# The order of all five programs within an iteration, written out step by step

### What does this kernel compute?

```python
h = layer_norm(x @ fc0_w + fc0_b, ln0_g, ln0_b)            # 64 x 64 pixels, 32 channels
for i in range(4):
    x_ft = rfft2(h)                                         # only 24 x 12 modes are kept
    out_ft[:, :, :12, :12]  = einsum('bixy,ioxy->boxy', x_ft[:, :, :12, :12],  w1[i])
    out_ft[:, :, -12:, :12] = einsum('bixy,ioxy->boxy', x_ft[:, :, -12:, :12], w2[i])
    h = irfft2(out_ft) + einsum('bchw,oc->bohw', h, conv_w[i]) + conv_b[i]
    h = layer_norm(h, ln_g[i], ln_b[i])                     # over channels
    if i < 3: h = gelu(h)
h = gelu(gelu(h @ fc1_w + fc1_b) @ fc2_w + fc2_b) @ fc3_w + fc3_b
```

### What does the change do?

The tables give way to one branch for each step, in each program, and so places change. On TensorE a mode product's halves stand apart: one before and one after the variance sums in steps 0 and 7, one in step 1 and one in step 2; the last `forward_y` moves to the head of step 4. The mode products' PSUM banks are swapped, and their waits with them. ScalarE, VectorE and GpSimd take their operations in another order: GpSimd computes the root before `low_h`, VectorE has `deviation` before `normalize` in step 0 and after `mix_low` in step 2. The sync engine's loads and stores trade places in steps 0 and 2 to 6. Iterations beyond the forward transform (`g > FORWARD`) keep their order. The core of the diff, with TensorE's block in full:

```diff
-        return inv_ps[f % 2][:, f // 2 * KX * NV * QI:(f // 2 + 1) * KX * NV * QI]
+        return inv_ps[1 - f % 2][:, f // 2 * KX * NV * QI:(f // 2 + 1) * KX * NV * QI]
...
-    TURN_AT = {4: 0, 5: 1, 6: 2}
-
-    MIX_AT = {(0, 0): ((1, 0),), (0, 1): ((1, 1),), (1, 0): ((2, 0),), (1, 1): ((2, 1),)}
-    FIRST_MIX_AT = NCH - 1
-    FORWARD_Y_AT = {(2, 0): 0, (2, 1): 1, (3, 0): 2, (3, 1): 3}
-    TAKE_Y_AT = {2: ((), (0,)), 3: ((1,), (2, 3))}
-    FORWARD_W_AT = 4
-    VARY_AT = {5: 0, 6: 1}
-    INVERSE_AT = {(5, 1): (0,), (6, 0): (1,), (6, 1): (2, 3)}
-    TAKE_INVERSE_AT, LAST_TAKE_AT = {5: (0,), 6: (1, 2)}, {6: (0, 1, 2, 3)}
-    TAKE_INVERSE_FIRST_AT = {7: (3,)}
+
+    LAST_TAKE_AT = {6: (0, 1, 2, 3)}
     LAST_INVERSE_AT = {(6, 0): (0, 1), (6, 1): (2, 3)}
...
-                    pe.wait_ge(s["inv_half"], D_FILLS * (g + 3 - nq + 1) - 1)
+                    pe.wait_ge(s["inv_half"], D_FILLS * (g + 3 - nq) + 2)
+            if (n, half) == (MIX_FILLS - 1, 0) and has_inverse(g + 3):
+
+                pe.wait_ge(s["inv_half"], D_FILLS * (g + 3 - nq) + 3)
...
+                elif t == 0:
+                    if following:
+                        convolve(g + 1, t)
+                        conv_modes(g + 1, t)
+                    if mixed_late:
+                        mix(g - 2, 1, 0)
+                    if g >= 0:
+                        add_var(g, NCH - 1)
+                    if mixed_late:
+                        mix(g - 2, 1, 1)
+                elif t == 1:
+                    if following:
+                        convolve(g + 1, t)
+                        conv_modes(g + 1, t)
+                    if mixed_late:
+                        mix(g - 2, 2, 0)
+                    if following:
+                        add_var(g + 1, t - 1)
+                elif t == 2:
+                    if following:
+                        convolve(g + 1, t)
+                        conv_modes(g + 1, t)
+                    if mixed_late:
+                        mix(g - 2, 2, 1)
+                    if forward:
+                        forward_y(g - 1, 0)
+                    if forward:
+                        forward_y(g - 1, 1)
+                    if following:
+                        add_var(g + 1, t - 1)
+                elif t == 3:
+                    if following:
+                        convolve(g + 1, t)
+                        conv_modes(g + 1, t)
+                    if forward:
+                        forward_y(g - 1, 2)
+                    if following:
+                        add_var(g + 1, t - 1)
+                elif t == 4:
+                    if forward:
+                        forward_y(g - 1, 3)
+                    if following:
+                        convolve(g + 1, t)
+                        conv_modes(g + 1, t)
+                    if following:
+                        add_var(g + 1, t - 1)
+                    if forward:
+                        forward_w(g - 1)
+                elif t == 5:
+                    if following:
+                        convolve(g + 1, t)
+                        conv_modes(g + 1, t)
+                    if following:
+                        add_var(g + 1, t - 1)
+                    if forward:
+                        vary(g - 1, 0)
+                    if inverse:
+                        inverse_w(g + 2, 0)
+                elif t == 6:
+                    if following:
+                        convolve(g + 1, t)
+                        conv_modes(g + 1, t)
+                    if following:
+                        add_var(g + 1, t - 1)
+                    if forward:
+                        vary(g - 1, 1)
+                    if inverse:
+                        inverse_w(g + 2, 1)
+                    if inverse:
+                        inverse_w(g + 2, 2)
+                    if inverse:
+                        inverse_w(g + 2, 3)
+                elif t == 7:
+                    if following:
+                        convolve(g + 1, t)
+                        conv_modes(g + 1, t)
+                    if mixed_now:
+                        mix(g - 1, 0, 0)
+                    if following:
+                        add_var(g + 1, t - 1)
+                    if mixed_now:
+                        mix(g - 1, 0, 1)
...
```

More of the change, by code:

```diff
@@ L264, in takes @@
     def takes(g, t):
-        return (TAKE_INVERSE_AT if g <= FORWARD else LAST_TAKE_AT).get(t, ()) if has_inverse(g + 2) else ()
-    def first_takes(g, t):
-        return TAKE_INVERSE_FIRST_AT.get(t, ()) if g <= FORWARD and has_inverse(g + 2) else ()
+        return LAST_TAKE_AT.get(t, ()) if has_inverse(g + 2) else ()
     def inverses(g, t, late):
-        return (INVERSE_AT if g <= FORWARD else LAST_INVERSE_AT).get((t, late), ()) if has_inverse(g + 2) else ()
+        return LAST_INVERSE_AT.get((t, late), ()) if has_inverse(g + 2) else ()
     def has_last_modes(g):
@@ L339, in load_weights @@
         def load_weights(layer, piece):
+            if layer > 1 and piece == 0:
+                sp.wait_ge(s["mix_done"], MIX_FILLS * nq * (layer - 1))
             n = MODES * CH // WEIGHT_PIECES
@@ L429, in sp_program @@
             for t in range(NCH):
[L430 to L435, removed]
+                layer, quad = divmod(g - 2, nq)
+                modes = has_forward(g - 2)
+                forward = has_forward(g - 1)
+                following = g + 1 < SLOTS
@@ L682, in pe_program @@
         pe.wait_ge(s["fc0_ready"], 1)
[L684 to L700, removed]
         for g in range(-1, SLOTS):
@@ L704, in pe_program @@
             for t in range(NCH):
[L705 to L713, removed]
+                forward = has_forward(g - 1)
+                inverse = has_inverse(g + 2)
+                mixed_late = has_forward(g - 2) and not has_last_modes(g - 2)
@@ L850, in act_program @@
                         take_spectra(g - 1, 0)
+                    if forward:
                         take_spectra(g - 1, 1)
[L852 to L855, removed]
+                elif t == 5:
+                    if g >= 0:
+                        gelu(g, t)
+                    if following:
+                        square(g + 1, t)
+                    if forward:
+                        take_variants(g - 1, 0)
+                    if g >= 0:
+                        high_h(g, t)
+                elif t == 6:
+                    if inverse:
+                        half_high(g + 2, 0)
+                    if forward:
+                        take_variants(g - 1, 1)
+                    if inverse:
+                        half_high(g + 2, 1)
+                    if g >= 0:
+                        gelu(g, t)
+                    if following:
+                        square(g + 1, t)
+                    if g >= 0:
+                        high_h(g, t)
+                elif t == 7:
+                    if inverse:
+                        half_high(g + 2, 2)
+                    if inverse:
+                        half_high(g + 2, 3)
+                    if g >= 0:
+                        gelu(g, t)
+                    if g >= 0:
+                        high_h(g, t)
+                    if following:
+                        square(g + 1, t)
@@ L1047, in dve_program @@
             for t in range(NCH):
-                for f in first_takes(g, t):
-                    half_low(g + 2, f)
-                if g >= 0:
+                forward = has_forward(g - 1)
+                inverse = has_inverse(g + 2)
+                mixed_late = has_forward(g - 2) and not has_last_modes(g - 2)
+                if g >= HEAD_FROM:
                     normalize(g, t)
-                if following:
-                    deviation(g + 1, t)
-                if g >= HEAD_FROM:
+                    if following:
+                        deviation(g + 1, t)
@@ L1055, in dve_program @@
                     last_state(g, t)
[L1056 to L1070, removed]
+                    if t % HALF_NCH == 0:
+                        root_ops(g, t, range(2))
+                    if following:
+                        late_square(g + 1, t)
+                    for f in takes(g, t):
+                        half_low(g + 2, f)
+                elif t == 0:
+                    if following:
+                        deviation(g + 1, t)
+                    if g >= 0:
+                        normalize(g, t)
+                    if (g, t) != (0, 0):
+                        root_ops(g, t, range(2))
+                elif t == 1:
+                    if g >= 0:
+                        normalize(g, t)
+                    if following:
+                        deviation(g + 1, t)
+                elif t == 2:
+                    if g >= 0:
+                        normalize(g, t)
+                    if mixed_late:
+                        mix_low(g - 2, 0)
+                    if mixed_late:
+                        mix_low(g - 2, 1)
+                    if following:
+                        deviation(g + 1, t)
```

(62 more changed lines are left out.)

170 lines of the change are left out of this document (155 added, 15 removed).

### What did one profiled run look like?

How to read it: one execution, slowest core, us unless ns; L and a number is a source line. 1 busy time by engine, 2 the same in 40 slices (tenths; PEclk the granted TensorE clock), 3 DMA queues, 4 the chain that set the end, 5 groups by cost and what they waited for, 6 DMA issues and landing times.

```text
span 1088.7 us, 31168 instructions; the slowest of 8 cores (1078.5 to 1088.7 us)
## 1 busy us (share of the span) xinstructions
PE 908.1 (83%) x12993; PEld 593.1 (54%) x12993; DVE 599.3 (55%) x1129; ACT 598.4 (55%) x1058; POOL 524.2 (48%) x762
## 2 busy tenths in 40 slices
PE   6467987998798899789988987989789596996878
PEld 2134665776676677667767774333212154555743
DVE  4746555664656665556656655545311576366356
ACT  2446556665665666566657665747578162641230
POOL 5895367763477844577634353545520251330020
PEclk9856599999988999888989998999889555555588
DMA  4658679768977877886677674444442200000000
GB/s 105 180 127 136 165 164 154 150 132 165 158 173 130 145 165 176 167 154 144 137 137 154 133 141 118 116 116 117 118 118 61 57 2 0 2 1 1 1 0 10
DMA packets 216154, 120.58 MB, mean 111 GB/s; under 512 B 183421, under 2 KB 184749, under 8 KB 216015
## 3 DMA queue, kind: packets, MB, share of 16 engines
q1 hardware_dynamic: 216015, 118.60, 52.1%
HBM read 61.52 MB, written 10.89 MB: 67 GB/s over the span
## 4 chain that ended last, share of the span: by engine, by line
PE 38%; ACT 11%; DVE 11%; SPq 11%; DMA 11%; issue 9%; POOL 8%; ACTq 0%; DVEq 0%; POOLq 0%
PE bank L203 13%; DMA scale<-rstd_dram 5%; SPq L412 4%; PE bank L1411 4%; DVE dev L906 3%; ACT dev L752 3%; POOL hidden L1153 3%; DMA rstd_dram<-rstd 3%; PE bank L642 3%; SPq L351 3%; SPq L388 2%; DMA spec_dram<-stage 2%; PE bank L506 2%; PE bank L604 2%; ACT squares L741 2%
## 5 line engine op out<-in xcount | busy, mean ns | idle before, releaser
L1153 POOL TENSOR_TENSOR hidden<-dev,hidden 128x512 f16<-128x512 f32 x160 | 192.3, 1204 | 218.9 <-ACT hidden L758 217.0
L752 ACT ACTIVATE dev<-dev,shift,gain 128x512 f32<-128x512 f32 x136 | 110.6, 813 | 173.1 <-DVE dev L906 170.3
L906 DVE TENSOR_TENSOR dev<-dev,scale 128x512 f32<-128x512 f32 x160 | 136.5, 853 | 105.4 <-DMA scale<-rstd_dram 104.7
L898 DVE TENSOR_SCALAR dev<-bank,bias 128x512 f32<-128x512 f32 x160 | 119.5, 747 | 106.6 <-PE bank L203 105.9
L741 ACT ACTIVATE squares<-dev 128x512 f32<-128x512 f32 x144 | 89.5, 621 | 53.2 <-DVE dev L898 53.2
L203 PE MATMUL bank<-inv_y,half_inv 104*128 104x256 f16 x768 | 115.6, 291 | 2.9 <-issue 2.9
L203 PEld LDWEIGHTS bank<-inv_y,half_inv 104*128 104x128 f16 x768 | 98.0, 147 | 35.7 <-issue 11.4
L506 PE MATMUL bank<-squares,mean_sel 128*32 128x64 f32 x2560 | 78.7, 248 | 46.2 <-ACT squares L741 42.5
L203 PE MATMUL bank<-hidden,conv_w 128*128 128x512 f16 x384 | 113.8, 408 | 0.8 <-DVE dev L898 0.8
L203 PE MATMUL bank<-fwd_y,rows 128*128 128x52 f16 x1536 | 102.3, 228 | 2.1 <-DMA rows<-hidden 1.7
L604 PE MATMUL bank<-variants,mix_w 128*32 128x16 f32 x4992 | 61.3, 188 | 49.9 <-issue 38.2
(11 more groups left out here) (279 smaller groups left out, 1560.3 us busy)
## 6 DMA issues: line engine op xcount, KB each, us to landing
scale<-rstd_dram SPq DMA_DIRECT2D x160, 256.0 KB, 3.9
mix_w<-in_mix_w SPq DMA_DIRECT2D x16, 624.0 KB, 5.6
mix_w<-hidden SPq DMA_DIRECT2D x132, 64.0 KB, 2.0
rstd_dram<-rstd SPq DMA_DIRECT2D x160, 32.0 KB
spec_dram<-stage SPq DMA_DIRECT2D x32, 156.0 KB, 3.8
mixed<-spec_dram SPq DMA_DIRECT2D x16, 312.0 KB, 3.4
variants<-hidden SPq DMA_DIRECT2D x60, 64.0 KB, 2.0
rows<-hidden SPq DMA_TRANSPOSE x128
```

The costliest lines, as they stand in the source:

```text
L752: act.activation(chunk, chunk, ACT.Gelu if 1 <= P < LAYERS else ACT.Identity, bias=shift[:, P:P + 1], scale=gain[:, P:P + 1]).then_inc(s[" ...
L898: dve.tensor_scalar(dev_chunk(g, t), conv_bank(g, t)[:], 1 / W_SCALE, bias[:, P:P + 1], ALU.mult, ALU.add).then_inc(s["dev_ready"], 1)
L906: dve.tensor_tensor(d, d, scale[n % SCALES][:], ALU.mult).then_inc(s["normed"], 1)
L1153: pool.tensor_tensor(state[:, QCOLS + t * CHUNK:QCOLS + (t + 1) * CHUNK], dev_chunk(g, t), state[:, t * CHUNK:(t + 1) * CHUNK], ALU.subtra ...
```

### How long did it take before?

| | before |
|---|---|
| time, median of 3 | 1090.97 us (1088.94 to 1092.81) |
| profiled execution | 1090.47 us |
| its span on the slowest core, core 6 | 1088.7 us |
| TensorE (PE) busy | 908.1 us, 83% |
| VectorE (DVE) busy | 599.3 us, 55% |
| ScalarE (ACT) busy | 598.4 us, 55% |
| GpSimd (POOL) busy | 524.2 us, 48% |

### Faster or slower?

Change in run time: -2.6%.

| | before | after |
|---|---|---|
| time, median | 1091.89 us (4 runs, 1088.94 to 1093.38) | 1063.21 us (4 runs, 1061.01 to 1066.51) |
| span of the profiled execution | 1088.7 us (core 6) | 1059.0 us (core 1) |
| TensorE busy | 908.1 us | 899.7 us |

The ratio is 0.9743, 95% interval 0.9709 to 0.9777: 28.7 us faster, where 19 were forecast. The instructions are the same 31168. In a few runs the cores of one die took some per cent longer at a lower granted clock; ratios, and the means over cores further down, leave those runs out.

What follows compares the result with a forecast made beforehand. The prediction took TensorE to bound the kernel where the change acts, with 58.6 us idle between 150 and 680 us. Savings of 26 us and a 7 us charge gave 1091 - 26 + 7 = 1072 us, between 1044 and 1092.

Steps and rivals of the forecast that it cites:

- This chain runs beside TensorE, so I count nothing.: GpSimd starts the root ahead of the low state; the scale arrives some 1.5 us earlier twice an iteration, counted as nothing.
- 11 us from the mode product's halves: Half a mode product between convolution and variance sums in the first two steps takes 11 of 15.6 us waiting off.
- 9 us from the swapped banks: First mode product asks only for the first three low halves, the last one later: 9 of 11.3 us saved.
- 6 us from thinning the tiny matmuls: Spreading mode-product halves among other TensorE work thins the densest run of tiny matmuls: 6 of 31.7 us idle saved.
- 7 us of new waits: Charge for VectorE taking mixed modes before the third deviation and ScalarE variants and inverse modes before the seventh GELU.
- The way to the other side: In-order takes delay the deviation and the convolution's bank: one more microsecond TensorE idle per iteration, about 1107 us; slower 0.16.

### Why was the prediction right in the total and wrong in the cause?

The main cause of the measured outcome, 1091.89 to 1063.21 us, is GpSimd's order. In the kernel before, the ten GpSimd steps of the root (1/sqrt of the variances) stood behind the low state of the same step; the low state waits for ScalarE's high state, and so for a normalization with an earlier root's scale. The change puts the root first. With this exchange undone in the changed kernel it took 1090.67 us, all of the gain lost; with GpSimd's program changed alone the kernel took 1074.11 us (ratio 0.9825), 18.1 of 28.7 us. The exchange by itself is worth 10.8 us; the rest needs the weight parts out of the root's way and the sync engine's new order behind it. With GpSimd and the sync engine changed and nothing else it took 1069.86 us, 22.4 us less.

- **"This chain runs beside TensorE, so I count nothing."** This is the step that failed. I saw the root starting sooner and gave it 0 us, because TensorE was 83% busy. GpSimd and the sync engine changed alone gave 22.4 us (1069.86 us). The chain was no side line: GpSimd and the queue, with ScalarE and VectorE between, fed themselves through the low state. VectorE's wait for scales shows it: 48.5 us before and 18.5 us with these two changed (70 to 650 us, mean of eight cores). TensorE's idle time in 28 half iterations fell from 69.2 to 56.8 us with it, though its wait for squares did not shrink (24.2 us, 19.1 before). Its busy time fell too, from 453.9 to 445.1 us, at a granted clock of 0.945 instead of 0.916; why the clock rose is not shown.
- **11 us from the mode product's halves that cover the wait for squares.** The wait did fall, from 19.1 to 8.3 us with TensorE's program changed alone, and the kernel took 1087.53 us, ratio 0.9953. So the term's size was right and its worth was not: what went from squares came back as a wait for transposed rows, from 1.7 to 16.4 us. Covering this wait only carried TensorE to the next late input.
- **9 us from the swapped banks.** Changed alone, with the wait for the low halves split, they gave a ratio of 0.9980 (0.9952 to 1.0008): the wait for low halves fell from 10.5 to 3.9 us and the one for squares rose from 19.1 to 35.1 us. The reading of the change was off by one, too: the first product now asks for two low halves, where it had asked for three, and the last product asks for the third.
- **6 us from thinning the tiny matmuls.** The gaps with no releaser in the mode products didn't fall: 34.3 us before and 39.7 us after, between 70 and 650 us. Where they stand goes by the count of matmuls and not by what lies around them (last section).
- **7 us of new waits** as a charge: VectorE's wait for the mixed modes grew from 24.7 to 41.5 us, and TensorE met new waits of 7.3 us for the low half of the forward transform in the changed kernel, one of them alone 4.4 us. The way to the other side, one more microsecond of TensorE idle in each of 16 iterations, didn't come.

So the sum of 1072 us came within 9 us of the measured 1063 by luck, as it was made of the wrong terms. TensorE's wait for squares falls from 22.5 to 3.1 us in the changed kernel (mean of eight cores) and its mode products wait for low halves no more; but with GpSimd's exchange undone the first is still only 8.8 us and the second still gone, and the kernel is no faster than before. The chain that ended last had pointed there at the start: sync queue, DMA, GpSimd, VectorE and ScalarE held 52% of it, TensorE 38%.

The Trainium skill, on its page Perfetto Trace Analysis, section Optimization Strategy, tells one to take the busiest engine's gaps and find which instruction releases them, then to make that dependency start sooner or complete faster. The trace agrees only in part: the releaser named was ScalarE's square, but most of the gain came while the wait for it stayed (24.2 us with GpSimd and the sync engine changed, 19.1 before), from the place of GpSimd's low state, several links back.

What stays open: the shares. They depend on what else is changed. The sync engine's order alone gives nothing (0.9999), on top of the exchange 4 us of the cores' mean span, and on top of GpSimd's whole program 7 us; the orders of ScalarE and VectorE may add 4 us more (1060.1 to 1055.7 us, with a spread of about 3 us between runs), TensorE's nothing (1055.7 and 1056.5 us). The circle of root, store, scale, normalization and low state was closed in a third of the turns of the kernel before at most (the normalization waited for its scale in 73 of 240); in the others another engine's order held a link. And 1.7 us less root delay in each of 28 half iterations, 47 us in all, gave only 22.3 us there. So it was the limit for part of the turns, not for all. That undoing the exchange takes back everything says that the gain needs it, as the changed orders close the loop more often (199 of 240 turns) than the old ones did. How much of the gain is TensorE's faster clock, and what raised it, is open too.

### What carries over to other kernels?

Before a wait of the busiest engine is priced, follow its releaser back until the chain meets an instruction that waits for the same chain's earlier turn: such a circle can set the pace even where every engine in it is half idle, as here. Then look for an instruction in it that stands, in its engine's program, behind another that it doesn't need; exchanging the two cost nothing here. Check as well that nothing long stands right ahead of it in its new place, as the 2.4 us weight part did. A wait that a new order covers on the busiest engine is worth nothing until the time of the next late input is known.

### What did the runs show of the hardware?

TensorE's gaps without a releaser stand at fixed counts. On the eight cores of the kernel before there are 193 such gaps, each over 0.15 us, in front of mode-product matmuls, and they stand at only 29 places if TensorE's matmuls are counted from the start: 725, 853, 1360, 1487, 2120 and so on, each within 4 of a multiple of 126.5 from the first. Of the 33 such gaps in front of other matmuls 31 fit that spacing too. The changed kernel has 215 gaps at 31 places, and 23 of these are places of before to within one matmul, though TensorE's order is another. So they fall by how many matmuls have gone by, and moving work about did not thin them. What TensorE does there no run tells. Their length does change with other engines' orders: 31.5 us before, 22.8 with GpSimd and the sync engine changed, 19.7 with the banks swapped (70 to 650 us, mean of eight cores).

A long GpSimd step can hold a short VectorE step. VectorE's step ahead of the root usually takes 0.20 us. With the exchange alone it started 38 times while GpSimd ran its 2.4 us weight part (eight cores, whole program), and each time it ended 0.05 to 0.06 us after that part ended, so that it took up to 2.29 us.

Idle time of TensorE and its granted clock (the mean share of full speed) do not move together in one way. With the four other engines changed and TensorE not, the 28 half iterations took 500.8 us, with 445.3 us busy and 55.5 us idle at a granted clock of 0.947; with TensorE changed too, also 500.8 us, but 455.0 us busy and 45.8 us idle at 0.931. TensorE's new order took 9.7 us of idle time out, and the same instructions were busy 9.7 us longer. But against the kernel before (453.9 us busy, 69.2 idle, 0.916) both are less idle at a higher clock. Whether the fuller engine caused the lower clock in the first pair, or chance and another limit made the two lengths equal, no run here tells.

The sync engine's own waits were a poor price: with its program changed on top of the exchange, its wait for the root's store to land fell by more than 20 us and its wait for GpSimd's root rose by about as much, while the ratio went from 0.9893 (0.9863 to 0.9923) to 0.9873 (0.9831 to 0.9916).

The Trainium skill, on its page Perfetto Trace Analysis, section DMA Instruction — HWDGE (DVE, Sync), warns that the completion of a write, above all one to HBM, can come surprisingly late. The trace agrees in that the landing is a link by itself: in the kernel before the store was issued at 449.38 to 451.90 us and the scale that waits for it at 455.90, 4.0 us later.
